# Two expert layers: tokens gathered tile by tile from a list made on TensorE, in place of a scatter

**Profiler page.** The page is one execution under the profiler, slowest core; times in us unless marked ns, Lnnn a source line. Parts: engine busy times, 40 slices in busy tenths (PEclk is TensorE's granted clock), DMA queues, the critical chain, the costliest instruction groups (busy, mean ns, idle before and its releaser), DMA issues. The chain is left out here.

```text
span 2556.8 us, 52861 instructions
## 1 busy us (share of the span) xinstructions
PE 1820.6 (71%) x16380; PEld 1498.7 (59%) x16412; DVE 1530.2 (60%) x6160; ACT 1341.2 (52%) x3162; POOL 1027.6 (40%) x1489
## 2 busy tenths in 40 slices
PE   2688888888888463788884889928888946049830
PEld 2555555555555263688773788818888846048830
DVE  0168888888888565023455777737888856112555
ACT  1378888888888211355553777724444411036730
POOL 1023333333333003774564677622222200675765
PEclk8889999999999756899997999959999975579975
DMA  8499988998998301288721011110000010148843
GB/s 244 162 308 309 298 301 295 300 298 295 300 302 291 98 1 48 68 268 256 222 55 34 12 34 30 34 32 1 1 1 1 1 34 1 58 146 249 255 131 87
DMA packets 260684, 374.83 MB, mean 147 GB/s; under 512 B 28096, under 2 KB 210112, under 8 KB 260416
## 3 DMA queue, kind: packets, MB, share of 16 engines
q1 hardware_dynamic: 142960, 287.38, 34.6%
q10 hardware_dynamic: 101072, 50.54, 6.9%
q0 software_dynamic: 16384, 33.59, 4.7%
HBM read 166.36 MB, written 164.89 MB: 130 GB/s over the span
## 5 line engine op out<-in xcount | busy, mean ns | idle before, releaser
L680 POOL TENSOR_SCALAR_AFFINE_SELECT attend_raw_relative<-attend_raw_relative 128x508 f32<-128x508 f32 x256 | 161.4, 654 | 574.3 <-ACT attend_raw_relative L516 574.3
L1218 POOL DMA_INDIRECT expert_in<-moe_z,moe_slots x256 | 245.5, 959 | 160.8 <-issue 85.0
L1230 POOL DMA_INDIRECT moe_route_got<-expert_out,moe_slots x256 | 243.7, 952 | 152.9 <-issue 72.5
L436 PE MATMUL attend_turn_bank<-ident,attend_score 128*128 128x128 f32 x1536 | 241.6, 284 | 70.5 <-DVE attend_heads L601 50.0
L1446 DVE COPY moe_route_y<-moe_route_bank 128x128 f32<-128x128 f32 x304 | 87.9, 290 | 338.2 <-PE moe_route_bank L1325 317.4
L516 ACT COPY attend_raw_relative<-attend_rel_bank 128x768 f32<-128x768 f32 x256 | 205.0, 801 | 114.2 <-PE attend_rel_bank L409 106.6
L436 PEld LDWEIGHTS attend_turn_bank<-ident,attend_score 128*128 128x128 f32 x1536 | 166.1, 141 | 151.3 <-DVE attend_heads L601 65.2
L522 ACT ACTIVATE attend_prob_t<-attend_turn_bank 128x384 f32<-128x384 f32 x512 | 229.2, 488 | 34.8 <-PE attend_turn_bank L436 34.6
L580 DVE CUSTOM_DVE_ANT_0 attend_score<-attend_score_bank,attend_relative 128x128 f32<-128x128 f32 x512 | 146.9, 287 | 128.3 <-PE attend_score_bank L409 68.4
L589 DVE TENSOR_SCALAR attend_score<-attend_score,attend_extreme 128x256 f32<-128x256 f32 x512 | 218.9, 428 | 0.0
L526 ACT ACTIVATE attend_score<-attend_score,attend_extreme 128x128 f32<-128x128 f32 x512 | 208.5, 407 | 13.1 <-DVE attend_extreme L583 9.8
(11 more groups left out here) (296 smaller groups left out, 4822.8 us busy)
## 6 DMA issues: line engine op xcount, KB each, us to landing
shear<-attend_raw_relative SPq DMA_DIRECT2D x128, 768.0 KB, 5.0
attend_relative<-shear SPq DMA_DIRECT2D x128, 768.0 KB, 6.9
moe_route_w_now<-moe_w SPq DMA_DIRECT2D x304, 129.0 KB
moe_route_rows_sb<-expert_in ACTq DMA_DIRECT2D x76, 256.0 KB
expert_out<-moe_route_y ACTq DMA_DIRECT2D x76, 256.0 KB
expert_in<-zeros ACTq DMA_DIRECT2D x1, 10240.0 KB, 40.9
qk_heads<-project_qk SPq DMA_DIRECT2D x32, 256.0 KB, 2.0
heads_qk<-qk_heads SPq DMA_DIRECT2D x128, 64.0 KB
```

Of the source, the lines that this page charges most:

```text
L436: mm = nc.tensor.transpose(bank[:, j * P:(j + 1) * P], score[:, (h - LAG) % RING, j * P:(j + 1) * P], c.ident[:, :])
L680: m = nc.gpsimd.affine_select(out=future, in_=future, compare_op=ALU.is_ge, fill=-BIG, base=1 - P, pattern=[[0, QUAD], [1, P - 1]], channe ...
L1218: nc.gpsimd.indirect_dma_start(c.expert_in, bass.IndirectOffsetOnAxis(ex.slots[:, at:at + 1], 0), ex.z[:, BLK * t + m // TOPK, :], None).t ...
L1230: nc.gpsimd.indirect_dma_start(got[t % GOT][:, m, :], None, c.expert_out[0:(t // BPG + 1) * S * P, :], bass.IndirectOffsetOnAxis(ex.slots[ ...
```

**Timings so far.**

| what | value |
|---|---|
| time, median of 3 runs (lowest to highest) | 2563.38 us (2557.12 to 2563.83) |
| profiled execution: time / span | 2558.69 us / 2556.8 us |
| busy: TensorE, VectorE, ScalarE, GpSimd | 71%, 60%, 52%, 40% |
| mean granted TensorE clock | 0.875 of full |
| GpSimd scatters (L1218) | 256 calls, 245.5 us busy |
| GpSimd gathers back (L1230) | 256 calls, 243.7 us busy |
| DMA that clears `expert_in` | 10240 KB, 40.9 us to landing |
| VectorE, L1079, one call of 128 x 896 | 1092 ns |

**Task.**

```python
# layer 0: 14 routed experts (top 2, gates renormalised) and 2 shared ones
def _ffn(xn, rw, W1, W2):
    h = xn * rsqrt(mean(xn * xn) + RMS_EPS) * rw
    return silu(h @ W1) @ W2                      # 128 -> 256 -> 128
gates = softmax(xf @ router_w);  top_v, top_i = top_k(gates, 2)
masked = zeros_like(gates).at[n, top_i].set(top_v);  masked /= masked.sum(-1) + EPS
out = einsum('end,ne->nd', routed, masked) + shared.sum(0)
# layer 1: 8 routed experts (top 2), gelu, layer norm with weight and bias ahead
hn2 = layernorm(x1, ln2_w, ln2_b)
topw, topi = top_k(softmax(hn2 @ router_w.T), 2)
hmid = gelu(einsum('th,ehf->tef', hn2, w1))
y = einsum('tef,efh->th', hmid * gates[:, :, None], w2)
x = _layernorm(x + x1 + y)                        # (the outer residual is added too)
```

**Patch.**

1. The scatter and `expert_in` go, and with them the clearing. The normalised rows are written to HBM once, in token order (`tokens`), during `score_tokens`.
2. `choose_experts` also makes `taken`, the list of tokens of each tile: for 16 parts of 8 columns of pairs VectorE writes a one-hot of the row within the tile (128 x 8 x 128), a one-hot of the tile (128 x 8 x S) and its product with the token number (128 x 8 x S); TensorE sums 8 products of 128x128 by 128xS for each part. S is the tiles of a half: 77 in layer 0, 71 in layer 1.
3. In `route` GpSimd gathers the 128 rows of each step by one indirect DMA straight to SBUF, eight steps ahead; 154 steps in layer 0 and 142 in layer 1. The gathers of the results come after all of these.
4. Both halves of the shared experts follow the steps.
5. `load_experts` goes: the loads, the hidden bias (TensorE) and the scaling (now GpSimd) are done inside `score_tokens`.
6. The loops of `project_heads` are unrolled.

```diff
-        self.expert_in = dr("expert_in", [SLOT_TILES * P, D])
+        self.tokens = dr("tokens", [TOK, D])
         self.expert_out = dr("expert_out", [SLOT_TILES * P, D])
         self.x3 = dr("x3", [B, T, D])
-        self.zeros = sb("zeros", [P, D])
...
-            nc.vector.memset(c.zeros[:, :], 0.0).then_inc(diagonal, 1)
-
-        @block.scalar
-        def _(act):
-            act.wait_ge(diagonal, 3)
-            act.dma_start(c.expert_in.rearrange("(p s) d -> p s d", p=P), c.zeros[:, :].unsqueeze(1).broadcast_to(
-                [P, SLOT_TILES, D])).then_inc(c.cleared, 16)
...
-            with sp.Fori(0, PARTS // 2 - 1) as i:
+            for i in range(PARTS // 2 - 1):
...
-            with pe.Fori(0, PARTS // 2) as i:
+            for i in range(PARTS // 2):
...
-        self.group_steps = -(-(TOPK * NT // GROUPS + n) // 8) * 8
-        self.table_len = GROUPS * self.group_steps
+        self.group_steps = (TOPK * TOK // GROUPS + n * (P - 1)) // P
+        self.table_len = -(-GROUPS * self.group_steps // LOADED) * LOADED
+        self.taken = sb("taken", [P, GROUPS, self.group_steps], I32)
...
+            sp.dma_start(router[:, :], a["router0" if shared else "router1_t"]).then_inc(weights_in, 16)
+            sp.dma_start(factor[:, :], scale).then_inc(weights_in, 16)
+            if bias is not None:
+                sp.dma_start(shift[:, :], bias).then_inc(weights_in, 16)
+            sp.dma_start(ex.w1[:, :, 0:H2], ex.w1_dram.rearrange("e c h -> c e h")).then_inc(experts_in, 16)
+            for k in range(2):
+                sp.dma_start(ex.w2[:, :, k * D:(k + 1) * D], ex.w2_dram[:, k * P:(k + 1) * P, :].rearrange("e p d -> p e d")
+                             ).then_inc(experts_in, 16)
+            for k in range(NT // PART):
+                sp.wait_ge(z_ready, (k + 1) * PART // GRP)
+                sp.dma_start(token_rows[:, k * PART:(k + 1) * PART, :], ex.z[:, k * PART:(k + 1) * PART, :]
+                             ).then_inc(c.tokens_out[ex.name], 16)
...
+            def bias_of_hidden():
+                pe.wait_ge(experts_in, 48)
+                for e in range(n):
+                    for k in range(2):
+                        mm = nc.tensor.matmul(hidden[:, e, k:k + 1], ex.w1[:, e, k * P:(k + 1) * P], shift[:, :],
+                                              start=True, stop=True)
+                mm.then_inc(multiplied, 1)
...
+                if g == groups - 4 and bias is not None:
+                    bias_of_hidden()
...
+        @block.gpsimd
+        def _(pool):
+            pool.wait_ge(weights_in, loads)
+            pool.wait_ge(experts_in, 48)
+            if bias is None:
+                nc.gpsimd.memset(ex.w1[:, :, H2:], 0.0)
+            else:
+                pool.wait_ge(multiplied, 1)
+            for e in range(n):
+                nc.gpsimd.tensor_scalar(ex.w1[:, e, 0:H2], ex.w1[:, e, 0:H2], factor[:, e * per:e * per + 1], None, ALU.mult)
...
+            for part in range(NT // PART):
+                u, r = part // (half // PART), part % 2
+                pe.wait_ge(lows_done, part + 1)
+                pe.wait_ge(valued, part + 1)
+                for k in range(COLS):
+                    mm = nc.tensor.matmul(token_bank[u][:, 0:S], at_low[r][:, k, :], at_token[r][:, k, :],
+                                          start=part % (half // PART) == 0 and k == 0,
+                                          stop=(part + 1) % (half // PART) == 0 and k == COLS - 1)
+                mm.then_inc(inverted, 1)
...
+            nc.vector.tensor_scalar(high_i[:, :], ex.slots[:, :], P.bit_length() - 1, None, ALU.arith_shift_right
+                                    ).then_inc(vector_did, 1)
+            did("high_int")
+            nc.vector.tensor_copy(high[:, :], high_i[:, :]).then_inc(vector_did, 1)
+            did("high")
+            nc.vector.tensor_copy(slot_all[:, :], ex.slots[:, :]).then_inc(vector_did, 1)
+            did("slot_all")
+            nc.vector.scalar_tensor_tensor(out=low[:, :], in0=high[:, :], scalar=-float(P), in1=slot_all[:, :],
+                                           op0=ALU.mult, op1=ALU.add).then_inc(vector_did, 1)
+            did("low")
+
+            def take_tokens(u):
+                dve.wait_ge(inverted, (u + 1) * half // PART)
+                nc.vector.tensor_copy(ex.taken[:, u, :], token_bank[u][:, 0:S])
+
+            for part in range(NT // PART):
+                u, r, cols = part // (half // PART), part % 2, slice(part * COLS, (part + 1) * COLS)
+                wait_past(dve, inverted, part - 1)
+                nc.vector.tensor_tensor(at_step[r][:, :, :], along(step_no[:, u * S:(u + 1) * S], COLS), bcast(high[:, cols], S),
+                                        ALU.is_equal).then_inc(steps_done, 1)
+                nc.vector.tensor_tensor(at_low[r][:, :, :], along(low_no[:, :], COLS), bcast(low[:, cols], P), ALU.is_equal
+                                        ).then_inc(lows_done, 1)
+                dve.wait_ge(steps_done, part + 1)
+                nc.vector.tensor_tensor(at_token[r][:, :, :], at_step[r][:, :, :], bcast(token_no[:, cols], S), ALU.mult
+                                        ).then_inc(valued, 1)
+                if part == half // PART:
+                    take_tokens(0)
+            take_tokens(1)
             nc.vector.tensor_tensor(gate_sum[:, :], top[:, 0, :], top[:, 1, :], ALU.add).then_inc(vector_did, 1)
             did("gate_sum")
...
-            pool.wait_ge(c.cleared, 16)
-            for t in range(B):
-                if t >= 2:
-                    pool.wait_ge(sent[t % 2], 16 * BLK * TOPK * (t // 2))
-                for m in range(BLK * TOPK):
-                    at = BLK * TOPK * t + m
-                    nc.gpsimd.indirect_dma_start(c.expert_in, bass.IndirectOffsetOnAxis(ex.slots[:, at:at + 1], 0),
-                                                 ex.z[:, BLK * t + m // TOPK, :], None).then_inc(sent[t % 2], 16)
-            for u in range(2):
-                pool.wait_ge(sent[u], 8 * BLK * TOPK * B)
+            pool.wait_ge(c.tokens_out[ex.name], 16 * 4)
+            for s in range(STEPS):
+                wait_past(pool, turned, s - TAKEN + 1)
+                nc.gpsimd.indirect_dma_start(rows_sb[:, s % TAKEN, :], None, c.tokens,
+                                             bass.IndirectOffsetOnAxis(ex.taken[:, s // S, s % S:s % S + 1], 0)
+                                             ).then_inc(taken[s % TAKEN], 16)
             for t in range(B):
                 if t % BPG == 0:
+                    chunks = -(-(t // BPG + 1) * S // CH)
                     for u in range(2):
...
             def turn(s):
-                if s % CH == 0:
-                    q = s // CH
-                    pe.wait_ge(rows_in[q % 3], 16 * (q // 3 + 1))
+                pe.wait_ge(taken[s % TAKEN], 16 * (s // TAKEN + 1))
                 wait_past(pe, rows_ready, s - 1)
-                nc.tensor.transpose(turn_bank[s % 2][:, 0:P], rows_sb[:, s // CH % 3, s % CH, :], c.ident[:, :]
+                nc.tensor.transpose(turn_bank[s % 2][:, 0:P], rows_sb[:, s % TAKEN, :], c.ident[:, :]
                                     ).then_inc(turned, 1)
...
-            if shared:
-                pe.wait_ge(folded, 1)
-                shared_experts(0)
-                pe.wait_ge(s_ready, 4 * BPG)
...
-                shared_experts(1)
+                pe.wait_ge(folded, 1)
+                shared_experts()
...
-                for t in range(BPG):
-                    add_shared(t)
-            due = lambda t: min(S + (t + LEAD) * S // BPG, STEPS)
-            for s in range(due(0)):
+            for s in range(STEPS):
                 output(s)
             for t in range(B):
-                steps = range(due(t), due(t + 1))
-                if shared and t >= BPG:
+                if shared:
                     add_shared(t)
                     dve.wait_ge(acc_out, t + 1)
                 first_sum(t)
-                for s in steps[0:2]:
-                    output(s)
                 second_sum(t)
-                for s in steps[2:3]:
-                    output(s)
                 statistics(t)
-                for s in steps[3:4]:
-                    output(s)
                 aggregate(t)
-                for s in steps[4:]:
-                    output(s)
                 if t >= BEHIND:
                     keep(t - BEHIND)
             for t in range(B - BEHIND, B):
...
-            load_experts(nc, c, ex, a["rms_w_t"], None)
-            send_to_experts(nc, c, ex, True)
+            send_to_experts(nc, c, ex, True, a["rms_w_t"], None)
```

More of the change, by code:

```diff
@@ L227, in _ @@
                 act.dma_start(heads.e[at, :, P + 1:W], rows[:, :, 1:T]).then_inc(e_in, 16)
-            with act.Fori(0, PARTS // 2) as i:
+            for i in range(PARTS // 2):
                 for u in range(2):
@@ L238, in _ @@
             nc.vector.memset(heads.e[:, :, :], 0.0).then_inc(cleared, 1)
```

(110 more changed lines are left out.)

80 lines of the change are left out of this document (30 added, 50 removed).

**Forecast.** GpSimd's indirect DMAs were taken to pace the routes and VectorE the serial list: -34 routes, -40 + 7 loading, -28 start, +98 list sum to +3 us, giving 2566 us, range 2538 to 2594.

**Outcome.** The edit hardly moved the run time (+0.31%).

The kernel with the change took 2569.14 us (median of 10 runs, 2567.3 to 2572.41), the kernel before 2562.13 us beside it: a ratio of 1.0031, 95% interval 1.0021 to 1.0041. It is slower, by 0.2 to 0.4%. The profiled executions have spans of 2569.6 and 2556.8 us, so the traces differ by 12.8 us, somewhat more than the medians do (7.0 us).

What follows compares the result with a forecast made beforehand.

Steps and rivals of the forecast that it cites:

- open sign: Whole kernel: terms of some 100 us cancel, so faster 0.38, within 0.3% 0.24, slower 0.38.
- one to slower and one to faster: Slower: TensorE's lower clock in the list, near 2585 us with ring stalls; faster: projection gains over 35 us, near 2550.
- the list is serial: Making the token list in both choice stages: nothing overlaps it, so its +98 us for both layers counts in full.
- the list at 49 us per layer: Choice stages: VectorE needs 2.75 us per part, 44 us for 16 parts, and some 5 us of conversions and waits.
- strongest way to slower: List: TensorE stays at its lower clock, 3.2 us per part against VectorE's 2.75; 8 us more per layer.
- The stalls of the eight-deep ring: Ring stalls, named beside TensorE's lower clock, could add as much as its 8 us per layer, ending near 2585 us.
- the start at -28 us: Setup and projection: without the clearing the projection starts about 25 us earlier, and unrolling may give 3.
- the routes at -34 us: Route stages: GpSimd runs without a break, 338 us in layer 1 against 355, so 17 us less in each layer.
- the loading at -40 + 7 us: Expert load stage, about 20 us, goes in both layers: -40; hidden-bias products then lie in the scoring: +7.

**Why the prediction was right or wrong.**

The forecast was 2566 us with a range of 2538 to 2594, and an open sign (0.38 faster, 0.38 slower, 0.24 within 0.3%). The measured 2569.1 us lies 3 us from it, slower by 0.31%. The main cause of that outcome is the list of tokens: with it left out, and all the rest of the change kept, the kernel took 2452.3 us, 117 us less. It makes the two choice stages 120 us longer (46.0 to 106.1 and 31.3 to 91.3 us), while everything else in the change gives back 107 us by the traces (45.6 at the start, 38.3 - 7.4 for the loading, 32.7 in the two routes, less 1.9 elsewhere). Two terms of the sum were badly sized, in opposite directions (22.1 us more for the list, 17.6 us more gained at the start), and it is luck that they cancel and the total came out 3 us from the forecast. Both had been named as ways to miss it, one to slower and one to faster; they came together.

**Right: the list is serial.** No engine had other work to overlap with it. The run without a list showed that the routes hardly change their length (362.7 and 353.3 us against 366.5 and 353.1), so that its whole cost reaches the end.

**Mis-sized: the list at 49 us per layer.** It measured 60. The list is made in 16 parts, each of three operations of VectorE and eight products of TensorE. VectorE's share was sized by proportion from one operation of 128x896 (1.09 us): 2.75 us per part and 5 us beside the parts. That was right, even a little high: unhindered, a part takes 2.56 us, 41 us for 16. The failed step is that VectorE alone sets the pace. TensorE does, at 3.42 us per part: 16 matmul instructions for the eight fp32 products of 128x128 by 128x77, at the lower of its two clock levels (1.2 of 2.4 GHz, 0.50 granted), with TensorE busy for 20.00 us of 20. VectorE waited 10.4 us between parts and 4.2 us at the end for it. With half of the products left out and the gathers kept off a repeated row, a part came down to VectorE's 2.56 us, the choices fell by 14.1 and 15.7 us and the kernel took 2537.7 us. The prediction had this as its strongest way to slower, with 8 us per layer; it came true, and cost 14 to 16. In the kernel before, the scoring stage's fp32 transposes and narrow products had already kept TensorE busy for 20 us of 20 at 0.50, which made it the likely case. The stalls of the eight-deep ring of gathered rows, feared beside it, did not come: GpSimd's gathers have one pause, of 4.5 us, in the two layers.

That is the place where a written rule and the trace part. The Trainium skill, in "TensorE: Matmul & The Clock Gate", section "What's actually happening", says that "the default state is throttled, and activity releases the throttle". By that rule the list would soon have run at 2.4 GHz and VectorE's 2.56 us would have set the part. Here 55 us of unbroken instructions did not release it, in either layer; the 128x448 products in bf16, tried ahead of the list, did. The type of the numbers alone is not the difference: the projection's own fp32 products went from 0.50 to 1.00 while TensorE worked without a gap (in the run with the clearing back and the small loads on SyncE's queue, 0.50 at 49 to 54 us and 1.00 at 57 to 62). What else made it, no run here tells apart.

How long the list would take at the upper level was not measured. A batch of that projection took 2.72 us at 0.50 and 1.31 at 1.00; by that proportion a part's products would take an estimated 1.65 us and VectorE would set the pace. So it is shown that TensorE sets the pace; that it would not at the upper clock level is an estimate.

**Mis-sized: the start at -28 us.** It measured -45.6. The prediction let the projection start 25 us earlier without the clearing and put 3 us down for its unrolled loops. The clearing cost 30.5 us, 5.5 more: with it alone put back the kernel took 2600.5 us. Bandwidth was not all of that. ScalarE stood for 28.3 us in the issue of a small load that shared the queue with the clearing; with the small loads on SyncE's queue the stage lost 12.9 of the 30.5 us, while the other 17.6 stayed, beside DMA engines at 357 GB/s. The larger miss is the loops: 15.1 us, five times what was put down. The change also loosened a wait in them, which neither its description nor the prediction counts: the first two of every four batches had waited for the copies of the batch just before them, now all wait for the one before that. By the traces this wait is nearly all of it: before, the first two of four batches started 2.20 and 2.28 us after the batch ahead of them, the other two, in the same loop, 1.38 and 1.31, and with the change nearly every batch 1.31. A turn of the loop holds eight batches, and its first one took no longer to start than the fifth (2.20 us both). No run had the one without the other.

**Right: the routes at -34 us.** They gave 32.7. GpSimd's indirect DMAs are the pace of these stages, at 1.25 us each nearly without pauses; 26 and 14 more of them were needed, and the stalls between halves went. From the first to the last of layer 1 it was 354.0 us before and 336.3 after, against 338 forecast. The prediction took 17 us for each layer; layer 0 gave 13.6 and layer 1 19.1. The shared experts, all moved behind the steps, stayed hidden (49 gathers in 60 us beside them).

**Right: the loading at -40 + 7 us.** It gave 38.3 and cost 7.4.

Put together: +3 forecast, +22.1 for the list, -17.6 for the start, and +5.3 from small misses (1.7 in the loading, 1.7 in the scoring and the routes, 1.9 in untouched stages) give the 12.8 us by which the spans differ. The medians differ by 7.0 us; the rest comes from the two profiled executions, of which the one after took longer than its median (2571.4 against 2569.1) and the one before less (2558.7 against 2562.1).

**What to carry to other kernels.**

When a step is handed from one engine to another in parts, size both engines, and TensorE at the clock that the trace shows for the same kind of product, not at the one of the busiest stage. A large DMA can cost twice, as it did here, by its bandwidth and by its queue: the engine that had to issue a small load behind it stood still, with all its later work. Read every wait in the diff of a loop, and not only its form. A sum of terms of 30 to 120 us that cancel tells the total and hides the terms; look at each alone: here the kernel with all of the change but its list, which then gathers wrong tokens, was 108 us faster than before.

**What the runs showed of the hardware that was not expected.**

- TensorE at the lower level for as long as the list lasts, 55 us of instructions without a gap, with the granted clock at 0.50 throughout; 56 products of 128x448 in bf16 raised it while they ran, and it was back at 0.50 behind a pause of 7.7 us. The fp32 products of the projection raised it too.
- Gathering one row of HBM again and again was slow. With every token's second choice gathered as token 0, the queue of the indirect DMAs spent 46.4% of the 16 engines' time on 8.20 MB in the first 183 us of the route of layer 1; with a list in which the rows of a gather all differ 21.0% on 9.50 MB, which is 2.6 times less per byte, and the stage was 25 us shorter. In layer 0 the same list cost the queue 34.1% for 9.41 MB, against 20.4% for 9.51 MB, yet the stage did not grow (366.8 us against 366.5 in the kernel with the whole list). Why the factor is smaller there is open. The kernel with the whole list gathers token 0 too, for the places that no pair takes (1792 of 18176 in layer 1), and its queue took 24.4% for 9.51 MB.
- The issue of one small load took 28.3 us on the queue that held the 10 MB DMA, while SyncE, on the other queue, issued three loads in 0.9 to 1.4 us each at the start of that time; with the small loads moved to SyncE's queue, each was issued in 0.4 to 1.1 us.
